# ALiBi key bias as rows of the score matmul instead of a bias tile, in a post-norm decoder layer

## The diff under test

The bias of a key, slope times position, becomes two rows of the stack (a high and a low half, against ones), so that both score matmuls contract over it; the rows of the maxima and the fixed rows move down by two. VectorE makes the rows of all 32 heads once, SyncE stores them to a table in memory, and each unit loads its four heads' rows from it. GpSimd's bias tiles, the tables of ScalarE's bias and the shift of the maxima go; VectorE adds one fixed tile with the diagonal's mask, and the exponential of a bank has one constant bias. The opening's loads of unit 1 come ahead of the copies of the fixed rows; unit 0 sends all four heads at once; the third piece of a head's scores goes ahead of the query's low half on VectorE; and all eight late splits go to GpSimd.

```diff
+BIAS_ROW, TOP_ROW, FAR_ROW = ROWS, ROWS + 2, ROWS + 4
...
+    bias_rows = [prob_t[0:H, 0, T * n:T * n + T] for n in range(2)]
...
-                row = ROWS + half
+                row = TOP_ROW + half
...
-        sp.wait_ge(rows_done, 6)
-        for n in range(2):
-
-            far_rows = prob_t[ROWS:P, 0, T * n:T * n + T].unsqueeze(1).broadcast_to([P - ROWS, HG, T])
-            for unit_par in range(2):
-                sp.dma_start(stack[ROWS:P, unit_par, n, :, :].bitcast(fp32), far_rows).then_inc(stack_ready, 16)
         load_w(1, Q)
         load_x(C)
         load_x(C + 1)
         load_w(1, K)
         load_x(C + 2)
         load_x(C + 3)
+        sp.wait_ge(rows_done, 7)
+        for unit_par in range(2):
+            for n in range(2):
+
+                far_rows = prob_t[ROWS:P, 0, T * n:T * n + T].unsqueeze(1).broadcast_to([P - ROWS, HG, T])
+                sp.dma_start(stack[ROWS:P, unit_par, n, :, :].bitcast(fp32), far_rows).then_inc(stack_ready, 16)
+        sp.wait_ge(bias_rows_done, 2)
+        sp.wait_ge(stack_ready, 64)
+        for half in (HI, LO):
+
+            row = BIAS_ROW + half
+            sp.dma_start(stack[row:row + 1, 0, 1, :, :].bitcast(fp32), bias_rows[half][0:HG]).then_inc(bias_in, 16)
+        for half in (HI, LO):
+            sp.dma_start(dram["bias_rows"][:, half, :, :], bias_rows[half]).then_inc(bias_rows_stored, 16)
 
         def step(s, par, batch):
+            if has(s, -2):
+                place_m(s - 2, par, 1)
+            if has(s, -1) and not (isinstance(s, int) and s == 1):
+                stack_head(s - 1, 1 - par, 3)
             if isinstance(s, int) and s == 1:
                 for n in range(C + XR, B * C):
                     load_x(n)
-                sp.wait_ge(stack_ready, 64)
-            if has(s, -2):
-                place_m(s - 2, par, 1)
-            if has(s, -1):
-                stack_head(s - 1, 1 - par, 3)
+                sp.wait_ge(bias_rows_stored, 32)
...
-                for j in range(HG - 1):
+                for j in range(HG if isinstance(s, int) and s == 0 else HG - 1):
                     stack_head(s, par, j)
+                if not (isinstance(s, int) and s == 0):
+                    wait(sp, t_scored, (s - 1) * HG * 3)
+                    sp.dma_start(stack[BIAS_ROW:BIAS_ROW + 2, par, 1, :, :].bitcast(fp32),
+                                 dram["bias_rows"][bass.ds(s % NG, 1), :, :, :].rearrange("a n j t -> (a n) j t")
+                                 ).then_inc(bias_in, 16)
...
-        def make_bias(h, slot):
-
-
-            wait(pool, biased, (h - 1) * 3)
-            settled(pool)
-            nc.gpsimd.tensor_tensor(bias_tile[:, slot, :], consts[:, RAMP:RAMP + T],
-                                    consts[:, bass.ds(h + SLOPE, 1)].broadcast_to([P, T]),
-                                    ALU.mult).then_inc(ramp_done, 1)
-            pool.wait_ge(ramp_done, h + 1)
-            nc.gpsimd.tensor_tensor(bias_tile[:, slot, T - P:T], bias_tile[:, slot, T - P:T],
-                                    consts[:, TRI:TRI + P], ALU.add).then_inc(bias_done, 1)
...
+        nc.gpsimd.memset(prob_t[BIAS_ROW:FAR_ROW, 0, T:2 * T], -1.0).then_inc(rows_done, 1)
         pool.wait_ge(rows_done, 6)
+        nc.gpsimd.memset(prob_t[BIAS_ROW:TOP_ROW, 0, 0:T], 1.0).then_inc(rows_done, 1)
+        pool.wait_ge(rows_done, 7)
+        nc.gpsimd.memset(diagonal[:, 0:T - P], 0.0).then_inc(diagonal_done, 1)
+        pool.wait_ge(diagonal_done, 1)
...
+        settled(pool)
+        nc.gpsimd.tensor_copy(diagonal[:, T - P:T], consts[:, TRI:TRI + P]).then_inc(diagonal_done, 1)
...
-                if j < 3 and has(s, -1):
-                    make_bias((s - 1) * HG + j + 1, (j + 1) % 2)
-                if j == 3 and has(s, 0):
-                    make_bias(s * HG, 0)
...
-                if j == 2 and isinstance(s, int) and s in LATE_SPLITS:
+                if isinstance(s, int) and s in LATE_SPLITS:
...
-                    act.wait_ge(tables_done, TB + 1)
+                    act.wait_ge(bias_rows_stored, 32)
+                    act.wait_ge(bias_in, 32)
...
-            nc.scalar.activation(m_half[HI][:, pair, :], m_row, ACT.Identity,
-                                 bias=m_shift[:, bass.ds(n, 1)]).then_inc(m_hi_done, 1)
+            nc.scalar.activation(m_half[HI][:, pair, :], m_row, ACT.Copy).then_inc(m_hi_done, 1)
...
-            first = KEYS_AT[TURNED[k][0]]
-            for i in TURNED[k]:
-                lo, width = KEYS_AT[i], T - P * i
-                last = nc.scalar.activation(prob_t[:, slot, lo:lo + width], t_score[k][:, lo - first:lo - first + width],
-                                            ACT.Exp, bias=exp_bias[:, bass.ds(h + i * HEADS, 1)], scale=scale)
-            last.then_inc(exp_done, 1)
+            lo, width = KEYS_AT[TURNED[k][0]], sum(T - P * i for i in TURNED[k])
+            nc.scalar.activation(prob_t[:, slot, lo:lo + width], t_score[k][:, 0:width], ACT.Exp,
+                                 bias=exp_up[:, 0:1], scale=scale).then_inc(exp_done, 1)
...
-                dve.wait_ge(bias_done, h + 1)
...
-                    in1=bias_tile[:, j % 2, T - width:T], scale=1.0, scalar=MASKED,
+                    in1=diagonal[:, T - width:T], scale=1.0, scalar=MASKED,
...
-            nc.vector.scalar_tensor_tensor(out=m_half[LO][:, pair, :], in0=m_row,
-                                           scalar=m_shift[:, bass.ds(u * 2 + pair, 1)],
-                                           in1=m_half[HI][:, pair, :].bitcast(fp32),
-                                           op0=ALU.add, op1=ALU.subtract).then_inc(m_done, 1)
-
-        def tables():
...
+            nc.vector.tensor_tensor(m_half[LO][:, pair, :], m_row, m_half[HI][:, pair, :].bitcast(fp32),
+                                    ALU.subtract).then_inc(m_done, 1)
+
+        def make_bias_rows():
+
+            dve.wait_ge(slopes_flipped, 1)
+            nc.vector.tensor_scalar(slope[:, :], t_score[1][0:H, 0:1], 1.0, None, ALU.mult).then_inc(slope_done, 1)
+            dve.wait_ge(slope_done, 1)
+            ramp = consts[0:H, RAMP:RAMP + T]
+            nc.vector.tensor_scalar(bias_rows[HI].bitcast(fp32r), ramp, slope[:, 0:1], None,
+                                    ALU.mult).then_inc(bias_rows_done, 1)
+            dve.wait_ge(bias_rows_done, 1)
+            nc.vector.scalar_tensor_tensor(out=bias_rows[LO].bitcast(fp32r), in0=ramp, scalar=slope[:, 0:1],
+                                           in1=bias_rows[HI], op0=ALU.mult, op1=ALU.subtract).then_inc(bias_rows_done, 1)
+            dve.wait_ge(diagonal_done, 2)
...
+                if scores:
+                    bias_scores(h, j, 2, (s - 1) * 2 + j // 2)
                 if j == 1 and has(s, 0):
                     qk_lo(s, par, Q)
-                if scores:
-                    bias_scores(h, j, 2, (s - 1) * 2 + j // 2)
...
-                if isinstance(s, int) and s in LATE_SPLITS and j == 3:
-                    for n in LATE_SPLITS[s][j]:
-                        dve.wait_ge(x_done, n)
-                        split_x(n)
...
+                if kind == V:
+                    flip_slopes()
                 for c in range(0 if kind == V else last_first, C):
-                    if kind == V and c == C // 2:
-                        flip_tables()
...
-                                        stack[0:ROWS, unit_par, 0, j, P * i:P * i + P],
-                                        stack[0:ROWS, unit_par, 1, j, 0:width], start=True, stop=True)
+                                        stack[0:TOP_ROW, unit_par, 0, j, P * i:P * i + P],
+                                        stack[0:TOP_ROW, unit_par, 1, j, 0:width], start=True, stop=True)
...
+        def flip_slopes():
             pe.wait_ge(consts_in, 32)
-            for i in range(TB):
-                last = nc.tensor.transpose(t_score[1][:, P * i:P * i + P], consts[:, RAMP + P * i:RAMP + P * i + P], ident)
-            last.then_inc(tables_flipped, 1)
+            nc.tensor.transpose(t_score[1][0:H, 0:P], consts[:, SLOPE:SLOPE + H], ident).then_inc(slopes_flipped, 1)
...
+                    if j == 0:
+                        pe.wait_ge(bias_in, 16 * (s + 1))
+                    if opening and j == 0:
+                        pe.wait_ge(stack_ready, 64)
...
-                        pe.wait_ge(stack_ready, 64)
-                        pe.wait_ge(tables_done, TB + 1)
+                        pe.wait_ge(slope_done, 1)
...
+    bias_rows = nc.dram_tensor("bias_rows", (NG, 2, HG, T), fp32, kind="Internal").ap()
```

More of the change, by code:

```diff
@@ L121, in attention @@
     att = sb("att", [P, TB, HG, HD], fp32)
-    exp_bias = sb("exp_bias", [P, TB * HEADS], fp32)
+    exp_up = sb("exp_up", [P, 1], fp32)
     top = sb("top", [P, 2, 2, TB], fp32)
@@ L134, in attention @@
     zero = sb("zero", [P, 1], fp32)
-    key_pos = sb("key_pos", [P, TB], fp32)
-    place_of = sb("place_of", [P, 5], fp32)
-    m_shift = sb("m_shift", [2 * TB, HEADS // 2], fp32)
```

(48 more changed lines are left out.)

## The program it belongs to

```python
scores = jnp.einsum('bqhd,bkhd->bhqk', q, k) * scale
alibi = slopes[:, None] * jnp.arange(1 - S, 1, dtype=jnp.float32)[None, :]
scores = scores + alibi[None, :, None, :]
causal = jnp.arange(S)[:, None] >= jnp.arange(S)[None, :]
scores = jnp.where(causal[None, None, :, :], scores, jnp.float32(-1000000000.0))
attn = jax.nn.softmax(scores, axis=-1)
```

## Baseline

| what | before |
|---|---|
| time, median of 3 (lowest, highest) | 1514.41 us (1513.96, 1517.08) |
| profiled execution, its span | 1514.06 us, 1512.3 us |
| TensorE busy in the span | 1486.3 us (98%) |
| TensorE busy, 20 to 40 us, granted clock | 13.78 us, 0.83 |
| TensorE busy, 40 to 60 us, granted clock | 16.90 us, 1.00 |
| TensorE busy, 60 to 380 us, in each 40 us | 40.00 us |
| TensorE busy, 380 to 420 us, granted clock | 37.22 us, 0.96 |
| VectorE, ScalarE, GpSimd busy in the span | 45%, 42%, 29% |
| GpSimd: bias tiles, first line of two | 98.3 us, 64 tiles |

### Profiler output for the unedited kernel

One profiled execution on the slowest core, in us unless ns is written; L12 is line 12 of the kernel. 1 busy time (PEld: TensorE's weight loads), 2 busy tenths in 40 slices (PEclk: granted clock), 3 DMA queues, 4 the chain that ended last, 5 costly groups with the idle time before them and its releaser, 6 DMA issues.

```text
span 1512.3 us, 23777 instructions
## 1 busy us (share of the span) xinstructions
PE 1486.3 (98%) x7994; PEld 1089.9 (72%) x7994; DVE 678.3 (45%) x1294; ACT 634.7 (42%) x1021; POOL 440.4 (29%) x387
## 2 busy tenths in 40 slices
PE   7999999999999999999999999999999999999998
PEld 5788888888777888888888884544478844444786
DVE  4687777877775558612234564322100041222012
ACT  4576777777676333323234432311123322111332
POOL 5687777777772433444000000000000000000000
PEclk9999999999999999999999999999999999999999
DMA  8554554545535422233232321222222214222122
GB/s 244 158 138 130 125 149 116 153 108 148 168 99 182 139 84 84 98 125 111 63 97 85 91 84 56 84 69 83 69 70 70 84 61 148 72 80 83 56 70 98
DMA packets 66902, 160.02 MB, mean 106 GB/s; under 512 B 9616, under 2 KB 10896, under 8 KB 66832
## 3 DMA queue, kind: packets, MB, share of 16 engines
q1 hardware_dynamic: 66256, 158.05, 35.5%
q10 hardware_dynamic: 576, 1.05, 0.2%
HBM read 124.19 MB, written 8.39 MB: 88 GB/s over the span
## 4 chain that ended last, share of the span: by engine, by line
PE 71%; issue 1%; DVE 1%; ACT 0%; POOL 0%; DVEq 0%; POOLq 0%; ACTq 0%
PE bank L1886 26%; PE bank L1297 14%; PE bank L1930 12%; PE bank L1597 12%; PE bank L772 3%; PE bank L1942 1%; PE bank L822 1%; PE bank L794 0%; PE bank L1615 0%; PE bank L1319 0%; PE bank L1311 0%; PE bank L783 0%; PE bank L1895 0%; PE bank L1624 0%; DVE t_lo L586 0%
## 5 line engine op out<-in xcount | busy, mean ns | idle before, releaser
L1886 PE MATMUL bank<-x2t_hi,gu 128*128 128x512 f16 x896 | 339.6, 379 | 0.0
L1886 PE MATMUL bank<-x2t_lo,gu 128*128 128x512 f16 x896 | 339.6, 379 | 0.0
L772 PE MATMUL bank<-t_hi,w_hi 128*128 128x512 f32 x408 | 171.9, 421 | 8.0 <-POOL w_lo L342 5.9
L1886 PEld LDWEIGHTS bank<-x2t_hi,gu 128*128 128x128 f16 x896 | 87.7, 98 | 105.5 <-issue 0.5
L1886 PEld LDWEIGHTS bank<-x2t_lo,gu 128*128 128x128 f16 x896 | 87.7, 98 | 105.1
L772 PE MATMUL bank<-t_lo,w_hi 128*128 128x512 f32 x408 | 162.4, 398 | 0.0
L1930 PE MATMUL bank<-wd,h_hi 128*128 128x512 f32 x416 | 162.2, 390 | 0.0
L1930 PE MATMUL bank<-wd,h_lo 128*128 128x512 f32 x416 | 161.9, 389 | 0.0
L772 PE MATMUL bank<-t_hi,w_lo 128*128 128x512 f32 x408 | 161.6, 396 | 0.0
L614 DVE CUSTOM_DVE_ANT_0 biased_scores<-bank,bias_tile 128x512 f32<-128x512 f32 (+3 forms) x256 | 120.0, 487 | 84.2 <-PE bank L783 71.3
L1796 DVE SCALAR_TENSOR_TENSOR gated<-bank,gated 128x512 f32<-128x512 f32 x56 | 38.7, 691 | 245.4 <-PE bank L1886 245.4
(11 more groups left out here) (181 smaller groups left out, 2580.3 us busy)
## 6 DMA issues: line engine op xcount, KB each, us to landing
gu<-in_gate_up SPq DMA_DIRECT2D x56, 512.0 KB, 3.5
stack<-qk SPq DMA_DIRECT2D x192, 128.0 KB, 2.4
w_raw<-in_wqkv SPq DMA_DIRECT2D x46, 512.0 KB, 3.7
dw_raw<-in_dense SPq DMA_DIRECT2D x42, 512.0 KB, 3.5
ctx_raw<-in_ctx SPq DMA_DIRECT2D x64, 256.0 KB, 2.6
wd_raw<-in_down SPq DMA_DIRECT2D x56, 256.0 KB, 2.7
att_t_scratch<-att_t SPq DMA_DIRECT2D x16, 256.0 KB, 4.2
resid<-in_x SPq DMA_DIRECT2D x2, 2048.0 KB, 10.6
```

The source lines that it names most:

```text
L772: last = nc.tensor.matmul(proj[(par + kind) % 2][:, :], w_half[a][:, kind, c, :], x_half[b][:, batch, c, :], start=(n % (3 * C) == 0), sto ...
L1886: last = nc.tensor.matmul(bank[:, :], gu[:, p, g, c, :], x2t_half[half][:, b, c, :], start=(c == 0 and half == HI), stop=(c == C - 1 and h ...
```

## Measured

New time over old: 1.0332, so slower.

The changed kernel takes 1565.41 us (median of four runs, 1563.48 to 1568.43) against 1515.23 us for the kernel before (median of four runs as well): a ratio of 1.0332, 95% interval 1.0311 to 1.0353. It is 50 us slower; 6 us faster was forecast. The profiled execution took 1563.48 us, with a span of 1561.8 us.

A forecast was written before the change was run, and what follows sets the result against it. The prediction took the attention loop as bound by TensorE's matmuls. Opening 0 to 1 us, unit 1 2.5 us, attention's end 2.8 us plus 1 us for the clock: 6.3 to 7.3 us less; lower end taken, 1508 us, between 1503 and 1513.

The forecast's parts named there:

- Only TensorE's few idle places can pay: Attention loop, 60 to 380 us: TensorE is busy without a break, so gains come only from its idle places, 6.3 to 7.3 us.
- one unlikely way to the other side: Copies land after 32 us, first scores slip 5 us, clock halves twice, bias load late in units: 1518 us; slower overall 0.05.
- slips of the opening: Opening, in the unlikely case: fixed-row copies land after 32 us, so the heads and first scores slip by 5 us.
- The lower clock: Near 397 us: removing the gap there also removes the lower clock that follows it, by estimate 1 us.
- The opening: Start of the kernel: x and w_lo come some 4 us sooner, most lost again before the first scores; gain 0 to 1 us.
- Unit 1: Unit 1: TensorE's 2.9 us loss behind the last head's late rows goes, as all four heads are sent at once; 2.5 us.
- the attention's end: Near 397 us: scores no longer wait for VectorE's splits and a bias tile; gain 2.8 us, plus 1 us for the clock.

## Afterwards

### Why the prediction was wrong

The main cause: in each of 15 units SyncE issued the load of the bias rows behind nine copies of q and k, and TensorE stood for it at the unit's first scores, 39.1 us in all, with a lower clock behind most of these gaps. With the load moved ahead of these copies, and nothing else changed, the kernel took 1511.08 us instead of 1565.41 us; with such a load alone put into the kernel before, that took 1568.72 us instead of 1516.14 us.

- **"Only TensorE's few idle places can pay", as the attention loop is bound by its matmuls.** The forecast was 6.3 us less from such places, and nothing lost in the loop. This step failed. It is true of what the change takes away, and I used it for what the change adds as well. A loop without idle time has no room for a new wait: every microsecond of one is lost. The new load was priced nowhere in the sum; it appeared only at the end of one unlikely way to the other side, behind slips of the opening, at 1518 us in all. The slips did not come, the late load did. It cost 39.1 us of waits in 15 units, and by estimate 19 us more for the lower clock behind 11 of them.
- **That it would be late could be read before.** In the kernel before, the nine copies took SyncE 5.96 us in the loop; the next transfer went out at 213.13 us, and TensorE wanted the next unit's scores at 212.54 us. The issue alone was late, before any landing. The Trainium skill, "DMA: Bandwidth & Descriptors", section "Rules for kernel authors", says to issue a DMA early and to wait on its semaphore late. The trace agrees: issued 2.00 to 2.57 us before the scores it held up TensorE in all 15 units, and issued ahead of the nine copies it held up none.
- **The lower clock.** The sum had it for a gap that goes, at 1 us, and for no gap that comes. After one gap of 2.62 us the granted clock was 0.65 over 4.86 us, a mean of the two levels of 1.2 and 2.4 GHz, with products every 0.43 us at first and every 0.23 us behind that stretch. That is 1.7 us on top of the gap in that unit. It fell so behind 11 of the 15 gaps. The gap's length alone did not decide: it fell behind gaps of 2.41 to 3.33 us and stayed at 1.00 behind gaps of 2.04, 2.17, 2.50 and 3.17 us. In all a unit went from 25.9 to 29.8 us. Against the kernel with the load ahead, which has the same 7991 matmuls, TensorE's busy time is 1502.6 us instead of 1482.9 us, 19.7 us more (11 times 1.7 us is 18.7 us), and its idle time in the span 59.2 us instead of 23.2 us: together the 55.7 us between the two spans.
- **The opening: 0 to 1 us was forecast, and it lost some.** The forecast was that the first loads would come some 4 us sooner with the copies of the fixed rows behind them, and that most of this would be lost as SyncE waits for these copies before it sends the first heads. That held for the first scores: TensorE's wait of 5.9 us for w_lo, the low half of a weight, vanished (GpSimd began it 6.8 us sooner, at 22.09 us), and one of 9.0 us for the first heads came in its place. SyncE stood 8.5 us until the copies had landed and began the heads at 30.63 us, against 28.79 us before; the first scores started at 36.54 us, against 36.38 us. Missed was the clock: before, the 12 products between the gap and the first scores bore the lower clock, now they stand ahead of the gap and the scores bear it. From 36 to 40 us the granted clock was 0.50, with the load ahead as well as behind, against 0.99 before. This is read from the traces; no run changed the opening.
- **Unit 1 and the attention's end.** Both waits went. The ones on top, each row's maximum (2.9 us), and nearly all on m_lo, the low half of the maxima (3.3 us, now 0.3), are gone in the changed kernel and in the one with the load moved. One item was missed at the end: with all late splits on GpSimd, TensorE's wait for the last of them is 3.4 us when the load is early, against 2.1 us before on VectorE.
- **The sum without the load.** 6.3 to 7.3 us were forecast; with the load ahead of the copies the median is 5.1 us below the kernel before (a ratio of 0.9964, 0.9952 to 0.9977). By the transposes of V in one profiled execution of each, that kernel was 1.8 us in front at the third unit, where 2.5 to 3.5 us were forecast for the opening and unit 1, and 5.4 us at the last unit, so the attention's end gave 3.6 us of the 3.8 us forecast. As a wait of 2.6 us in unit 1 is gone, the opening lost some 0.8 us by estimate. The forecast of these terms was somewhat high. The missing term, 54 us by the load's place alone, was some eight times their sum.

### What to carry to other kernels

When the engine that bounds a loop is never idle there, removing work from other engines is worth nothing, and any new thing it waits for costs its full delay, once in each turn, and more where its clock falls behind the gap. For each new transfer, find its place in the issuing engine's list, add the issue time of what stands ahead of it and a landing time from the profile's page, and set the sum against the moment the consumer starts. Put the load where its source and its target are free, not beside the related copies.

### What the runs showed of the hardware

The load is small, 16 KB, and hardly quicker than a transfer of eight times its size. From its issue to the first matmul behind it passed 2.00 to 2.57 us in the 15 units, against a median of 2.4 us from issue to landing for a copy of 128 KB within the core from the same queue. The Trainium skill, "DMA: Bandwidth & Descriptors", section "Anatomy of one DMA — SWDGE (gpsimd) path", gives a fixed cost of about 2.0 us and a size term of bytes / 436e9 seconds for transfers issued by GpSimd, by estimate 2.04 us for 16 KB. Here the issuer was SyncE, and the 2.00 to 2.57 us, in which the matmul's start is included, lie near that figure.

SyncE's issue time is a resource of its own: nine copies of the heads took it 6.00 us, 0.67 us each, and the bias rows 0.26 us.

TensorE's clock after a short gap is not sure: the gaps of 2.04 to 3.33 us, one in each of 15 units, were followed by a granted clock of 0.65 or 0.66 over 4.9 us in 11 units and of 1.00 in four.
